# A fused transformer block on one core: the first attention stage in skewed order with fp32 products, and a plain last down product

### What does this kernel compute?

```python
# x: 128 sequences, 125 steps, 192 features; pooling leaves 62 steps
h = depthwise_conv7(x) + b_dw;  h = relu(w_pw @ h + b_pw);  h = maxpool2(h)
y = real(fft2(h))                            # over time and features
h = layernorm(y) * gamma + beta
h = h + attention(layernorm(h), 12 heads, causal) @ w_proj + b_proj
h = h + moe16_top4(layernorm(h) -> rms, swiglu)          # first experts
h = h + rwkv_block(layernorm(h))                         # recurrence, square-relu
h = h + moe4_top1(h)          # last experts: gelu(h @ W1[e] + b1[e]) @ W2[e] + b2[e]
```

### What was edited?

In the attention stage the weights that the fp32 products use are loaded as they are, the others are still split. The transform over features, that over time, the output projection and the gate become two plain fp32 matmuls (one over time) in place of five (three), with the second part padded with zeros to 128 rows. Their high and low parts are no longer made. All engines now follow one list of halves: tile c is in its attention, tile e, the next one, in the convolution product up to its queries, keys and values, tile t in its taps, and tile p finishes its gate.

In the last experts the down product is one fp32 matmul for each 128 hidden features in place of three fp32r ones, the biases ride in the spare rows of the second part of the up product's operand, and the copy `pick` with its matmuls goes. The tables' row order in memory changes to match.

```diff
-                        last = product5(nc, ps[:, 4 * u + g // 2, (g % 2) * 256:(g % 2) * 256 + 2 * KP], pk[u],
-                                        slice(g * P, (g + 1) * P), W, w_at("fft"), False, True, True)
+            def plain(out, act, tok, w):
+                nc.tensor.matmul(out, act[:, 0, tok], w[:, 0, :], start=True, stop=False, skip_group_check=True)
+                return nc.tensor.matmul(out, act[:, 1, tok], w[:, 1, :], start=False, stop=True, skip_group_check=True)
...
+        def spans(eng, half):
+            half(None, (0, 0), (0, 1), (1, 0))
+            with eng.Fori(0, NT // 2 - 1) as it:
+                half((it, 0), (it, 1), (it + 1, 0), (it + 1, 1))
+                half((it, 1), (it + 1, 0), (it + 1, 1), (it + 2, 0))
+            last = NT // 2 - 1
+            half((last, 0), (last, 1), None, None)
...
+            # TensorE: before the first half, tile (0, 0) goes alone up to its values
+            def half_of(p, c, e, t):        # each line on p or e only where there is one
+                turn3(*p)
+                scores(*c, 0)
+                gate(*p)
+                pointwise(*e)
+                turn_weights(*c, 0)
+                attend(*c, 0)
+                fourier(*e)
+                along_time(*e)
+                scores(*c, 1)
+                turn_weights(*c, 1)
+                turn1(*e)
+                attend(*c, 1)
+                query_key(*e)
+                turn2(*c)
+                value(*e)
+                project(*c)
...
+            # VectorE
+            def half_of(p, c, e, t):
+                masked(*c, 0)
+                choose(*p)
+                tap(*t, 1)
+                pool_pairs(*e)
+                turned(*c, 0)
+                tap(*t, 2)
+                attended(*c, 0)
+                tap(*t, 3)
+                spectrum(*e)
+                masked(*c, 1)
+                norm1(*e)
+                tap(*t, 4)
+                norm2(*e)
+                turned(*c, 1)
+                tap(*t, 5)
+                attended(*c, 1)
+                low1(*e)
+                tap(*t, 6)
+                conv_lows(*t)
+                residual(*c)
+                keys(*e)
+                values(*e)
+                norm3(*c)
...
+            # GpSimd
+            def half_of(p, c, e, t):
+                project_bias(*c)
+                below_maximum(*c, 0)
+                lows(*p)
+                rstd(*e, m1, v1, r1)
+                below_maximum(*c, 1)
+                rstd(*e, m2, v2, r2)
+                scales(*c)
+                own_values(*e)
...
+            # ScalarE
+            def half_of(p, c, e, t):
+                pack3(*p)
+                tap0(*t)
+                highs(*p)
+                router.exponentials(act, *p)
+                exponentials(*c, 0)
+                turned(*c, 0)
+                rectified(*e)
+                frequencies(*e)
+                sines(*e)
+                exponentials(*c, 1)
+                turned(*c, 1)
+                high1(*e)
+                pack2(*c)
+                conv_highs(*t)
+                queries(*e)
+                keys(*e)
+                other_values(*e)
...
     # last experts
-                        for n, (a, hlw) in enumerate(((hh, 0), (hh, 1), (hl, 0))):
-                            nc.tensor.matmul(ps[:, 5, 0:D], a[m % 2][:, c * P:(c + 1) * P],
-                                             W2[:, hlw, bass.ds(e, 1), c, :].rearrange("p a n -> p (a n)"),
-                                             start=c == 0 and n == 0, stop=False, skip_group_check=True)
-                    nc.tensor.matmul(ps[:, 5, 0:D], pick[m % W_][:, :], BR[:, HE:HE + D],
+                        nc.tensor.matmul(ps[:, 5, 0:D], hk[m % 2][:, c * P:(c + 1) * P],
+                                         W2[:, bass.ds(e, 1), c, :].rearrange("p a n -> p (a n)"),
+                                         start=c == 0, stop=False, skip_group_check=True)
+                    nc.tensor.matmul(ps[:, 5, 0:D], pk[m % W_][:, 3, :], BD[:, bass.ds(e, 1), :].rearrange("p a n -> p (a n)"),
                                      start=False, stop=True, skip_group_check=True).then_inc(down.sem, 1)
```

More of the change, by code:

```diff
@@ L409, in phase_a @@
         pk = two("pk", [P, 3, N], F32R)
+        pg = two("pg", [P, 2, N])
         bs = two("bs", [P, NG, KP])
@@ L501, in _ @@
                     sp.sem_inc(stack.passed, 1)
+                sp.wait_ge(loaded[u].sem, loaded[u].now(NT // 2, 0))
         @block.gpsimd
@@ L515, in _ @@
             pool.wait_ge(setup, 9)
[L516 to L568, removed]
@@ new lines, in rstd, with own_values @@
+            def rstd(it, u, m, v, r):
+                pool.wait_ge(m.sem, m.now(it, u))
+                pool.sem_inc(stack.passed, 1)
+                nc.gpsimd.tensor_scalar(ra[u][:, :], mv[u][:, :, 1], EPS, None, ALU.add).then_inc(v.sem, 1)
+                pool.wait_ge(v.sem, v.now(it, u))
+                nc.gpsimd.tensor_tensor(rs[u][:, :], ra[u][:, :], half[:, :], ALU.pow).then_inc(r.sem, 1)
+            def own_values(it, u):
+                pool.wait_ge(v_up.sem, v_up.now(it, u))
+                pool.wait_ge(r2.sem, r2.now(it, u))
+                pool.sem_inc(stack.passed, 1)
+                for b in range(2):
+                    nc.gpsimd.tensor_copy(
+                        vblk[u][64 * b:64 * b + 64, :, b, :, b, 0:HD],
+                        yb[u][64 * b:64 * b + 64, :, :].rearrange("p g (j a c) -> p g j a c", j=PAIRS, a=2)[:, :, :, b, :]
+                    ).then_inc(vd_up.sem, 1)
+                pool.wait_ge(vd_up.sem, vd_up.now(it, u))
+                pool.sem_inc(stack.passed, 1)
@@ new lines, in below_maximum, with project_bias @@
+            def below_maximum(it, u, pair):
+                pool.wait_ge(smax.sem, smax.now(it, 2 * u + pair))
+                nc.gpsimd.tensor_tensor(
+                    sm[u].rearrange("p g j (a c) -> p (g j a) c", a=2),
+                    sm[u].rearrange("p g j (a c) -> p (g j a) c", a=2),
+                    sm_mx[u][:, :].unsqueeze(2).to_broadcast([P, 2 * HEADS, TP]),
+                    ALU.subtract).then_inc(ssub.sem, 1)
+            def project_bias(it, u):
+                pool.wait_ge(n1.sem, n1.now(it, u))
+                nc.gpsimd.tensor_tensor(hb[u][:, :, :], hb[u][:, :, :], bcast_groups(row("bproj")), ALU.add).then_inc(hbias.sem, 1)
@@ new lines, in norm1 @@
+            def norm1(it, u):
+                dve.wait_ge(xl.sem, xl.last(it, u))
+                norm_center(nc, dve, stack, nb[u], yb[u], mv[u], row("gamma"), m1, a1, it, u)
+                dve.wait_ge(a1.sem, a1.now(it, u))
+                dve.wait_ge(r1.sem, r1.now(it, u))
+                dve.wait_ge(st_base[u].sem, st_base[u].last(it, 0))
+                norm_finish(nc, hb[u], nb[u], rs[u], row("beta"), h0)
+                dve.wait_ge(h0.sem, h0.now(it, u))
+                norm_stats(nc, stack, dve, hb[u], st[u], mv[u], s2, m2, it, u)
@@ new lines, in norm2, with low1, keys @@
+            def norm2(it, u):
+                dve.wait_ge(r2.sem, r2.now(it, u))
+                norm_apply(nc, nb[u], hb[u], mv[u], rs[u], n1)
+            def low1(it, u):
+                dve.wait_ge(t1.sem, t1.now(it, u))
+                pack_low(nc, dve, ps, 4 * u, pk[u], p1h, p1l, it, u)
+            def keys(it, u):
+                dve.wait_ge(k_ps.sem, k_ps.now(it, u))
+                nc.vector.tensor_scalar(kx[u][0:D2, 1, 0, :], ps[0:D2, 4 * u + 1, :], col("even", 0, D2), col("bkeb", 0, D2),
+                                        ALU.mult, ALU.add).then_inc(kv_up.sem, 1)
+                nc.vector.tensor_scalar(kx[u][0:D2, 1, 1, :], ps[0:D2, 4 * u + 1, :], col("odd", 0, D2), col("bkob", 0, D2),
+                                        ALU.mult, ALU.add).then_inc(kv_up.sem, 1)
@@ new lines, in values, with masked @@
+            def values(it, u):
+                dve.wait_ge(v_ps.sem, v_ps.now(it, u))
+                nc.vector.tensor_tensor(split4(yb[u][:, :, :]), two_banks(u, 2, D),
+                                        row("bv").unsqueeze(1).unsqueeze(1).to_broadcast([P, 2, 2, D]), ALU.add).then_inc(v_up.sem, 1)
+            def masked(it, u, pair):
+                k = 2 * u + pair
+                dve.wait_ge(sc.sem, sc.now(it, k))
+                if pair == 1:
+                    dve.wait_ge(ptt.sem, ptt.now(it, k - 1))
+                s = ps[:, 4 * u:4 * u + 4, :].rearrange("p r (g s c) -> p g s r c", g=2, s=2)
+                for g in range(2):
+                    nc.vector.tensor_tensor(sm[u][:, g, 0:4, :], s[:, g, 0, :, :],
+                                            mask[:, :].unsqueeze(1).to_broadcast([P, 4, P]), ALU.add).then_inc(sadd.sem, 1)
+                    nc.vector.tensor_tensor(sm[u][:, g, 4:6, :], s[:, g, 1, 0:2, :],
+                                            mask[:, :].unsqueeze(1).to_broadcast([P, 2, P]), ALU.add).then_inc(sadd.sem, 1)
+                dve.wait_ge(sadd.sem, sadd.now(it, k))
```

(238 more changed lines are left out.)

584 lines of the change are left out of this document (185 added, 399 removed).

### Where does the old version spend its time?

The page is one execution under the profiler, slowest core; times in us unless marked ns, Lnnn a source line. Parts: engine busy times, 40 slices in busy tenths (PEclk is TensorE's granted clock), DMA queues, the critical chain, the costliest instruction groups (busy, mean ns, idle before and its releaser), DMA issues. The chain is left out here.

```text
span 4353.0 us, 63685 instructions
## 1 busy us (share of the span) xinstructions
PE 2621.8 (60%) x16874; PEld 2215.1 (51%) x16875; DVE 2897.0 (67%) x6650; ACT 1255.5 (29%) x2476; POOL 1626.0 (37%) x1855
## 2 busy tenths in 40 slices
PE   4666666656752969999923443425262535338999
PEld 2555454545541559999912432424251424237888
DVE  6666676676678977777748576766758585854222
ACT  2222222222223037777711212121211121222332
POOL 1321322232237035555443434434343434363443
PEclk9766666666665579999956666757575757667999
DMA  1101101101103024444320202011020202061221
GB/s 50 39 0 38 38 0 38 38 0 38 38 7 117 0 72 130 126 126 127 101 83 4 54 14 44 25 33 36 22 52 6 58 0 58 0 105 47 67 67 45
DMA packets 137559, 211.45 MB, mean 49 GB/s; under 512 B 33927, under 2 KB 99897, under 8 KB 137480
## 3 DMA queue, kind: packets, MB, share of 16 engines
q0 software_dynamic: 39168, 101.51, 9.1%
q1 hardware_dynamic: 98312, 109.14, 8.3%
HBM read 143.64 MB, written 71.63 MB: 49 GB/s over the span
## 5 line engine op out<-in xcount | busy, mean ns | idle before, releaser
L1272 POOL DMA_INDIRECT b_sb_X<-rows_b,b_sb_own x264 | 276.4, 1047 | 237.0 <-POOL b_sb_own L1269 209.4
L1754 POOL DMA_INDIRECT c_sb_e<-slot_rows,c_sb_ownslots x288 | 307.0, 1066 | 101.8 <-issue 85.5
L247 PE MATMUL c_ps<-c_sb_ident,c_sb_nb 128*128 128x128 f32 x192 | 49.5, 408 | 473.8 <-DVE c_sb_nb L240 346.1
L2108 PE MATMUL c_ps<-c_sb_WO,c_sb_t 128*128 128x192 f32 x128 | 50.3, 486 | 463.2 <-DVE c_sb_t L1954 463.2
L1371 PE MATMUL b_ps<-b_sb_W,b_sb_xk 128*128 x1320 | 283.4, 345 | 35.6 <-issue 35.0
L247 PEld LDWEIGHTS c_ps<-c_sb_ident,c_sb_nb 128*128 128x128 f32 x192 | 33.3, 207 | 487.4 <-DVE c_sb_nb L240 357.0
L125 PE MATMUL c_ps<-c_sb_pk,c_sb_W 128*128 128x512 f32 x960 | 268.8, 430 | 14.0 <-DVE c_sb_pk L277 14.0
L2108 PEld LDWEIGHTS c_ps<-c_sb_WO,c_sb_t 128*128 128x128 f32 x128 | 26.1, 249 | 483.2 <-DVE c_sb_t L1954 466.6
L582 DVE SCALAR_TENSOR_TENSOR a_sb_acc<-a_sb_xin,a_sb_cols,a_sb_acc 128x992 f32<-128x992 f32 x216 | 245.0, 1180 | 12.7 <-ACT a_sb_acc L741 12.2
L1532 DVE TENSOR_TENSOR d_sb_hl<-d_ps,d_sb_hh 128x768 fp32r<-128x768 f32 x66 | 63.2, 958 | 272.7 <-ACT d_sb_hh L1515 272.7
L1371 PEld LDWEIGHTS b_ps<-b_sb_W,b_sb_xk 128*128 128x128 f32 x1320 | 219.0, 190 | 43.0 <-issue 42.9
(11 more groups left out here) (379 smaller groups left out, 8267.0 us busy)
## 6 DMA issues: line engine op xcount, KB each, us to landing
slot_rows<-b_sb_y SPq DMA_DIRECT2D x264, 96.0 KB, 1.6
a_sb_xin<-x SPq DMA_DIRECT2D x18, 780.0 KB
rows_b<-a_sb_xs SPq DMA_DIRECT2D x16, 768.0 KB, 3.7
bw_stage<-b_w SPq DMA_DIRECT2D x36, 256.0 KB
base<-a_sb_hb SPq DMA_DIRECT2D x16, 384.0 KB, 2.3
c_sb_hb<-base SPq DMA_DIRECT2D x16, 384.0 KB, 8.5
rows_d<-c_sb_hb SPq DMA_DIRECT2D x16, 384.0 KB, 2.9
rows_d<-c_sb_yh SPq DMA_DIRECT2D x16, 384.0 KB
```

The source lines that it names most:

```text
L247: nc.tensor.transpose(ps[:, b0, g * P:(g + 1) * P], src[:, g, 0:P], ident[:, :])
L1272: nc.gpsimd.indirect_dma_start(X[j][:, 0:6, :].rearrange("p a n -> p (a n)").bitcast(F32), None, io["rows_b"], bass.IndirectOffsetOnAxis(o ...
L1754: nc.gpsimd.indirect_dma_start(ye[u][r], None, io["slot_rows"], bass.IndirectOffsetOnAxis(own_slots[u][:, r:r + 1], 0), bounds_check=P * B ...
L2108: nc.tensor.matmul(out, t1[u][:, tok], WO[:, 0, :], start=True, stop=False)
```

### How fast was the old version?

| engine | busy us of the span | share |
|---|---|---|
| TensorE matmul (PE) | 2621.8 | 60% |
| VectorE (DVE) | 2897.0 | 67% |
| ScalarE (ACT) | 1255.5 | 29% |
| GpSimd (POOL) | 1626.0 | 37% |

### What did the forecast say?

Waits along tile steps were taken to bind the attention stage: 64 + 6 + 6 + 4.7 + 2, less about 3, is 79.7 us a half, making it 0 to 30 us longer; last experts gain 20 to 25. Forecast 4362 us, 4265 to 4440.

### Faster or slower?

New time over old: 1.0393, so slower.

The changed kernel took 4526.05 us (median of four runs) against 4355.9 us before on the same chip: a ratio of 1.0393, 95% interval 1.0375 to 1.0411, some 170 us slower. The profiled execution has a span of 4523.5 us at a granted clock of 0.713 (0.723 before).

What follows compares the result with a forecast made beforehand.

Steps and rivals of the forecast that it cites:

- What bounds the stage: Attention stage: waits along the steps of its tiles bind it, no engine; 79.4 us a tile, TensorE and VectorE two thirds busy.
- The mechanism: Attention stage: each half carries a whole attention tile in order, 64 us, plus the other tile's work ahead in engine lists.
- The price of the other tile's work in a half: Attention half: 6 + 6 + 4.7 + 2 us of the other tile's work onto the 64 us chain, less about 3.
- convolution product, beyond the exponentials: Attention half: the convolution product, 12.3 us, covers about 6 us more than the wait for the exponentials.
- transforms and VectorE's work on them, before the second masking: Attention half: the other tile's transforms ahead of the second scores cost about 6 us.
- queries and keys, and values with the wait for the queries' copies, before the projection: Attention half: queries and keys 4.7 us, and an estimated 2 us for the values' product before the projection.
- the attention tile's own chain: Attention half: 40 us for two pairs with scores, then 23.5 to the turned third norm; 64 in all, less about 3.
- The last experts: Last experts: TensorE about 1 us a block shorter, GpSimd's 5.64 us circle loses only a 0.28 us copy; 20 to 25 us gained.
- The way to the other side: Attention stage: lighter VectorE and tighter TensorE lists let a half take 73 us, about 100 us less, 4240 us in all.

Runs made afterwards that it cites:

- attention put first: The projection-first kernel with TensorE's second scores and attending, VectorE's second masking and GpSimd's second-maximum subtraction also ahead of the next tile's work; 4307.64 us, ratio 0.9915.

### Why was the prediction wrong?

I forecast 4362 us, 4265 to 4440, with slower only a little likelier than faster; it is 4526.05 us.

The main cause of the loss is the new order of the attention stage, not its products: with the same plain products in the old pair order the kernel took 4237.59 us where the one before took 4342.77, and the changed kernel's ratio puts it at 4513 there, so the order costs about 276 us. The plain products gave 75 us back and the last experts some 30, which leaves the loss of 171 us. These three are differences in a chain between the same kernels, so they add up by construction; what the order would cost with the split products was not run.

**What bounds the stage: right.** I said that waits along a tile's steps bind it, not an engine. After the change VectorE is busy 281 of 500 us (344 before) at the same granted clock of 0.65, and the stage is 196 us longer.

**The mechanism: right.** I said that each half carries a whole attention tile and that the other tile's work stands ahead of it in an engine's list. With the attention tile's turn and projection moved ahead of the other tile's queries and values in TensorE's list, and nothing else, the kernel took 4360.91 us, 153 less, and a half 81.9 us in place of 92.1. The Trainium skill has this for TensorE's products in "TensorE: Matmul & The Clock Gate", section "Step-by-step: what each phase is for": "The MATMULs themselves stay in program order". The trace agrees: the projection starts at 609.54 us, behind the other tile's values of 4.58 us.

**The price of the other tile's work in a half: the step that failed.** I summed 79.7 us for a half, as long as a tile before, and it is 92.1. What stands ahead of the attention tile I had at 18.7 us, and it is 34.7. The measured column is worked out from the rows of one half, with the attention tile's own chain as the rest:

| part of a half | my sum, us | measured, us |
|---|---|---|
| convolution product, beyond the exponentials (544.4 to 552.3) | 6 | 7.9 |
| transforms and VectorE's work on them, before the second masking | 6 | 8.5 |
| the other tile's second norm and its turn, before the second pair of rows attends (583.0 to 587.6) | nothing | 4.5 |
| queries and keys, and values with the wait for the queries' copies, before the projection | 4.7 + 2 | 13.8 |
| the attention tile's own chain | 64 - 3 | 57.4 |
| a half | 79.7 | 92.1 |

The last of the other tile's terms was the worst. From the last attention result (592.65 us) to the projection (609.54) it is 16.9 us, of which the turn and its copies need 3.1, as the kernel with the projection put first shows (540.72 to 543.85). I had estimated the values at 2 us; they took 4.58, at a granted clock of 0.50, and TensorE waited 3.73 us for the queries' copies before them. Queries and keys took 6.45 us at a clock of 0.73, where I had halved a row at the full clock to 4.7. The row of the transforms is the 9.5 us from the first attended result to the second masking, less 1 for the scores. The own chain is even shorter than I had it, as the rows that I took it from do each step for two tiles; that hid a part of the error. Only its end is longer, 4.0 us from the turned third norm to the next masking: I had 1 for the scores and left out the 1.9 of the turn. With 15 halves the missing 12.4 us make 186 us: I had the stage 0 to 30 us longer, and it is 196.

**Why the pair order was not as long.** Two tiles side by side pay one wait together. In the kernel before, the first tile's masking to attended took 19.0 us and the second tile's result came 2 us later, so each of the two pairs (a pair is half of a tile's rows) cost some 21 us for two tiles together; in the new order one tile alone takes 25.3 us for its first pair and 21.8 for its second. The other tile's work that was to fill these waits is partly longer than they are, and what is longer is paid in full.

**The last experts: the size near, the reason wrong.** I expected 20 to 25 us because GpSimd's circle of scatter, landing and gather would bind and lose only one copy of 0.28 us. With the old attention stage and the changed last experts the kernel took 4312.44 us against 4342.77, ratio 0.9925 (0.9908 to 0.9941), some 30 us. But before the change TensorE bound this stage: its matmul rows fill 240.00 of 240 us at the full clock, and it waited for nothing in them. After, the chain that ends last runs through GpSimd's scatter and its landing, and TensorE waits for the gathered rows. The limit moved from TensorE's 5.70 us a block to GpSimd's 5.24, and 65 steps of 0.46 us are 30 us. That my circle of 5.64 us was as long as TensorE's block is no proof that it set the pace, and that its 0.28 us came near the gain is luck.

**The way to the other side** that I named, a half of 73 us through lighter lists, did not come: VectorE's list is lighter (52.5 us busy a half against 110.65 / 2 = 55.3 a tile before, 2.8 less where I had said 5), but no list was what bound the attention stage.

### What carries over to other kernels?

When two tiles are skewed on in-order engines, write down the chain of the tile that closes the loop and put its next step ahead of the other tile's in every engine's list; work that is longer than the wait it fills is paid, together with its own waits. Here, filling waits with unlike work did not reach two like tiles side by side, where each wait is shared: the best skewed order that was run took 4307.64 us, the pair order with the same products 4237.59. Judge an arithmetic change and an order change apart: here one gained 75 us and the other lost 276. And when an engine's circle and another engine's busy rows are equally long, look which of the two waits before you say which sets the pace.

### What did the runs show of the hardware that I had not expected?

An operation of VectorE with its operands in SBUF can be held by GpSimd: the four norm operations of L233 took 3.90 us in the kernel after, while GpSimd's subtraction (L568) ran from 574.68 to 577.54 us. With attention put first they took 1.41 us, where GpSimd had ended that subtraction and ran only operations of four elements a partition beside them. First GpSimd in the kernel after, then VectorE with attention put first:

```profile
574.68 2.86 POOL L568 TENSOR_TENSOR a_sb_sm<-a_sb_sm,a_sb_smmx 128x1536 f32<-128x1536 f32 x1 [2.09 <-DVE a_sb_smmx L704]
```

```profile
507.56 1.41 DVE L233 SCALAR_TENSOR_TENSOR a_sb_nb<-a_sb_yb,a_sb_mv,a_sb_rows 128x192 f32<-128x192 f32 x4
```

The Trainium skill says why in "SBUF — State Buffer", section "SBUF: two separate sides": the port pair that the two engines share is an exclusive lock, held for a whole instruction. The trace agrees with its direction. It is not new with the skewed order: in the kernel before, two steps of the convolution took VectorE 4.39 us beside the same subtraction and 1.89 without it. No run here took the contention away by itself, so its share of a half was not measured; on the attention tile's way it can be some 2.5 us at L233 and 1.4 at L733, the third norm.

Giving the waits other work did not raise the clock: from 500 to 1000 us it was 0.64 to 0.66 in all six kernels, the pair order and the skewed ones alike, with TensorE busy 61 to 66% of that stretch.
